# Routing's gate products in two PSUM banks, TensorE's turn in another order, blank tiles and tables made another way, and expert numbers loaded two per turn

**Profile.** One profiled execution on the slowest core, in us unless ns is written; L12 is line 12 of the kernel. 1 busy time (PEld: TensorE's weight loads), 2 busy tenths in 40 slices (PEclk: granted clock), 3 DMA queues, 4 the chain that ended last, 5 costly groups with the idle time before them and its releaser, 6 DMA issues. The chain is left out here.

```text
span 1220.3 us, 26234 instructions
## 1 busy us (share of the span) xinstructions
PE 917.9 (75%) x6849; PEld 581.5 (48%) x6850; DVE 745.2 (61%) x2398; ACT 608.0 (50%) x1340; POOL 786.5 (64%) x1171
## 2 busy tenths in 40 slices
PE   4577775389999999999998467787614897788780
PEld 1255554256666666666665255555412444444440
DVE  5248887446777777777776247777531565565561
ACT  6434554236666666666665245555302464554450
POOL 6267777657788788788786245776520465666665
PEclk9667776569999999999999569999955898998895
DMA  5000000134445544544443464431155122222210
GB/s 146 28 1 1 0 1 0 35 104 138 124 114 140 142 115 134 140 113 129 139 128 104 129 193 139 156 122 51 55 124 125 36 70 59 73 72 62 65 51 1
DMA packets 113693, 108.54 MB, mean 89 GB/s; under 512 B 13974, under 2 KB 106019, under 8 KB 113634
## 3 DMA queue, kind: packets, MB, share of 16 engines
q1 hardware_dynamic: 103746, 92.10, 26.9%
q0 software_dynamic: 6144, 12.71, 3.0%
q10 hardware_dynamic: 3744, 3.06, 1.2%
HBM read 32.02 MB, written 19.15 MB: 42 GB/s over the span
## 5 line engine op out<-in xcount | busy, mean ns | idle before, releaser
L755 ACT COPY second_sb<-s_ps 128x768 f32<-128x768 f32 x256 | 204.2, 798 | 118.4 <-PE s_ps L640 117.1
L706 DVE TENSOR_TENSOR prod<-s_ps,second_sb 128x768 f32<-128x768 f32 x256 | 232.8, 949 | 12.3 <-ACT second_sb L755 12.3
L737 POOL TENSOR_SCALAR_AFFINE_SELECT prod<-prod 128x512 f32<-128x512 f32 x256 | 162.5, 635 | 41.9 <-DVE prod L706 40.3
L698 DVE TENSOR_TENSOR rot_parts<-job_ps,rot_table 128x512 f32<-128x512 f32 x128 | 88.5, 691 | 125.6 <-PE job_ps L623 125.6
L623 PE MATMUL job_ps<-n_sb,wproj 128*128 (+1 forms) x512 | 154.1, 426 | 9.1 <-DVE rot_parts L698 8.2
L640 PE MATMUL s_ps<-queries,keys 32*128 32x256 f32 (+1 forms) x2048 | 147.8, 307 | 10.9 <-ACT second_sb L755 7.5
L640 PEld LDWEIGHTS s_ps<-queries,keys 32*128 32x128 f32 x2048 | 106.4, 189 | 84.8 <-ACT second_sb L755 67.1
L1370 POOL DMA_INDIRECT out<-final,taken x96 | 98.1, 1022 | 66.7 <-issue 39.2
L728 POOL TENSOR_TENSOR rot<-rot_parts 128x256 f32<-128x256 f32 x128 | 93.5, 730 | 63.1 <-DVE rot_parts L698 63.1
L653 PE MATMUL yT_ps<-prod,vpad 128*32 128x256 f32 (+1 forms) x2048 | 114.3, 343 | 12.7 <-POOL prod L737 12.7
L1318 PE MATMUL gu_ps<-w,xsT 128*128 x192 | 110.1, 657 | 0.0
(11 more groups left out here) (188 smaller groups left out, 1719.0 us busy)
## 6 DMA issues: line engine op xcount, KB each, us to landing
queries<-split SPq DMA_DIRECT2D x192, 128.0 KB, 2.4
keys<-split SPq DMA_DIRECT2D x192, 128.0 KB, 2.4
taken<-expert_rows SPq DMA_DIRECT2D x96, 129.5 KB, 2.1
x_sb<-in_L_attn_x SPq DMA_DIRECT2D x16, 256.0 KB, 2.9
xT<-n_sb SPq DMA_DIRECT2D x16, 256.0 KB, 2.4
yT<-n_sb SPq DMA_DIRECT2D x16, 256.0 KB, 2.6
w<-in_routed_gate SPq DMA_DIRECT2D x16, 256.0 KB, 3.5
w<-in_routed_up SPq DMA_DIRECT2D x16, 256.0 KB, 3.8
```

Source lines behind the costliest of these rows:

```text
L698: dve.tensor_tensor(parts[:, (k // 2) % 2, :, :], job_ps[:, :, :], table[:, :, :], ALU.mult).then_inc(job_out, 1)
L706: dve.tensor_tensor(prod[:, (k // 2) % 2, 2 * (k % 2):2 * (k % 2) + 2, 0:TRI], s1_ps[k % 2][:, :, 0:TRI], second[:, k % 2, :, :], ALU.mult ...
L737: pool.affine_select(tile, tile, pattern=[[0, 2 * J], [1, P]], compare_op=ALU.is_ge, fill=0.0, base=0, channel_multiplier=-1).then_inc(mas ...
L755: act.copy(second[:, k % 2, :, :], s2_ps[:, :, 0:TRI]).then_inc(second_out, 1)
```

**Old kernel.**

| what | value |
|---|---|
| median of three runs | 1223.23 us (1223.1 to 1228.2) |
| profiled execution, time | 1222.15 us |
| its span | 1220.3 us |
| routing, 790 to 880 us: busy PE, DVE, POOL, ACT | 67.75, 60.84, 59.10, 46.31 of 90 us |
| tables: product L1107, its sum L1108 | 1.23, 1.22 us |
| tables written (L1128 ends) | 899.70 us |
| last scatter of routing (L1139), start | 899.14 us |
| first write of a blank tile | 902.68 us |
| first load of an expert tile (L1269) | 926.35 us |
| bytes moved, 890 to 926 us | 151 GB/s |
| first store of expert rows (L1370), start | 956.51 us |
| granted TensorE clock, 966 to 1170 us | 0.91 to 0.96 |

**Reference program.**

```python
shared_out = _swiglu(x, shared_gate_w, shared_up_w, shared_down_w)
logits = x @ gate_w
topk_ids = jnp.argmax(logits, axis=-1)
topk_val = jnp.max(logits, axis=-1)
scores = jax.nn.sigmoid(topk_val)[:, None]
xs = x * scores
tokens_per_expert = jnp.zeros((E,), jnp.int32).at[topk_ids].add(1)
order = jnp.argsort(topk_ids)
sorted_x = xs[order]
g = _grouped_mm(sorted_x, routed_gate_w, tokens_per_expert)
u = _grouped_mm(sorted_x, routed_up_w, tokens_per_expert)
d = _grouped_mm(jax.nn.silu(g) * u, routed_down_w, tokens_per_expert)
inv = jnp.argsort(order)
routed_out = d[inv]
return (shared_out + routed_out).reshape(b, s, h)
```

**Change tried.** The gate product of the shared network goes to two PSUM banks, and the logits take over the bank of the transposed rows to make room. TensorE's turn runs gate 0, up 0 and gate 1 first, then the ranks, the output projection, up 1, the transposes, the shared down product and the logits. The hidden rows of the shared network are held twice. In the tables, the number of tiles ahead of each expert comes from a small TensorE product in place of a 32 x 32 product and a sum on VectorE. The blank tiles are written once the tables are there, without a wait for the scatters (that wait stands at the end of SyncE's program), with their rows read eight at a time. In the expert phase TensorE reads two expert numbers in each turn, and ScalarE runs the silu at the end of its turn. The diff, cut to its core:

```diff
-        earlier = sb("earlier", [P, NE, NE])
...
-        gate_sig = sb("gate_sig", [P, W])
+        gate_sig = sb("gate_sig", [P, 2, W])
         up_part = sb("up_part", [P, W])
-        shared_hidT = sb("d_hidT", [P, 2, W])
+        shared_hidT = sb("d_hidT", [P, 2, 2, W])
...
-        logits_ps = ps("logits_ps", [P, W])
+        logits_ps = n4T_ps
         rank_ps = ps("rank_ps", [P, TILES, P])
-        g_ps = ps("d_g", [P, W])
+        g_ps = [ps(f"d_g{i}", [P, W]) for i in range(2)]
...
         def write_tails(engine, half):
 
 
-            engine.wait_ge(tables_set, 1)
-            for p in range(2):
-                engine.wait_ge(scattered[p], NU // 2 * TILES * 16)
             mine = (NE + 1 - half + 1) // 2
             name = mybir.EngineType.Activation if half else mybir.EngineType.SP
             first = half * (NE + 1 - mine) + 2 * P
-            with engine.Fori(0, mine // 4, 1) as four:
-                for start in load_values(nc, name, tables[0:1, bass.ds(four * 4 + first, 4)], NROWS):
+            engine.wait_ge(tables_set, 1)
+            for some in range(0, mine, 8):
+                for start in load_values(nc, name, tables[0:1, first + some:first + min(some + 8, mine)], NROWS):
                     engine.dma_start(rows[bass.ds(start, P), :], blank[:, :].bitcast(FP32)).then_inc(tails_in[half], 16)
-            for n in range(mine // 4 * 4, mine):
-                start = load_values(nc, name, tables[0:1, first + n:first + n + 1], NROWS)[0]
-                engine.dma_start(rows[bass.ds(start, P), :], blank[:, :].bitcast(FP32)).then_inc(tails_in[half], 16)
             engine.wait_ge(tails_in[half], mine * 16)
...
             write_tails(sp, 0)
+            for p in range(2):
+                sp.wait_ge(scattered[p], NU // 2 * TILES * 16)
...
-                def gate_up(i):
-
-                    u = t - CHOOSE
-                    wait(pe, hid_done, 2 * u + i)
-                    pe.matmul(g_ps[:, :], lhsT=shared_w13[:, 0, i * P:(i + 1) * P], rhs=n4T[:, q, :], start=True, stop=True)
-                    pe.matmul(u_ps[:, :], lhsT=shared_w13[:, 1, i * P:(i + 1) * P], rhs=n4T[:, q, :], start=True, stop=True).then_inc(gu_done, 1)
+                c, p = t - CHOOSE, t - PLACE
+
+                def gate(i):
+
+                    wait(pe, hid_done, 2 * c + i - 1)
+                    pe.matmul(g_ps[i][:, :], lhsT=shared_w13[:, 0, i * P:(i + 1) * P], rhs=n4T[:, q, :], start=True, stop=True).then_inc(g_done, 1)
+
+                def up(i):
+
+                    wait(pe, part_done, 2 * c + i)
+                    pe.matmul(u_ps[:, :], lhsT=shared_w13[:, 1, i * P:(i + 1) * P], rhs=n4T[:, q, :], start=True, stop=True).then_inc(u_done, 1)
 
                 if hi == LOGITS:
                     pe.wait_ge(consts_in, CONSTS * 16)
                     pe.wait_ge(set_up, 2)
                     pe.wait_ge(shared_in, 48)
+                if lo <= CHOOSE <= hi:
+                    gate(0)
+                    up(0)
+                    gate(1)
                 if lo <= PLACE <= hi:
-                    u = t - PLACE
-                    pe.wait_ge(onehot_done, u + 1)
-                    wait(pe, picked_done, u)
-                    wait(pe, carry_done, u)
+                    pe.wait_ge(onehot_done, p + 1)
+                    wait(pe, picked_done, p)
...
-                    pe.wait_ge(hid_done, 2 * u + 2)
-                    wait(pe, shared_out, u)
-                    for k in range(TILES):
-                        for i in range(2):
-                            last = pe.matmul(s_ps[:, k * D:(k + 1) * D], lhsT=shared_hidT[:, i, k * P:(k + 1) * P], rhs=shared_w2[:, i, :],
-                                             start=(i == 0), stop=(i == 1))
-                    last.then_inc(shared_done, 1)
-                if lo <= CHOOSE <= hi:
-                    gate_up(0)
                 if lo == OUT:
                     pe.wait_ge(yT_in[par], (t - par) * 8 + 16)
                     wait(pe, z_n_done, t - 1)
                     for k in range(TILES):
                         last = pe.matmul(z_ps[par][:, k * D:(k + 1) * D], lhsT=yT[:, par, k * P:(k + 1) * P], rhs=wout[:, :], start=True, stop=True)
                     last.then_inc(z_done, 1)
+                if lo <= CHOOSE <= hi:
+                    up(1)
                 if lo <= LOGITS <= hi:
                     u = t - LOGITS
                     pe.wait_ge(n4_done, u + 1)
-                    wait(pe, n4T_sb, u)
+                    wait(pe, logits_read, u)
                     for k in range(TILES):
                         last = pe.transpose(n4T_ps[:, k * P:(k + 1) * P], n4[:, k * D:(k + 1) * D], ident[:, :])
                     last.then_inc(n4T_done, 1)
-                if lo <= CHOOSE <= hi:
-                    gate_up(1)
+                if lo <= PLACE <= hi:
+                    pe.wait_ge(hid_done, 2 * p + 2)
+                    wait(pe, shared_out, p)
+                    for k in range(TILES):
+                        for i in range(2):
+                            last = pe.matmul(s_ps[:, k * D:(k + 1) * D], lhsT=shared_hidT[:, par, i, k * P:(k + 1) * P], rhs=shared_w2[:, i, :],
+                                             start=(i == 0), stop=(i == 1))
+                    last.then_inc(shared_done, 1)
                 if lo <= LOGITS <= hi:
                     u = t - LOGITS
-                    wait(pe, logits_read, u)
                     pe.wait_ge(n4T_sb, u + 1)
                     for k in range(TILES):
-                        last = pe.matmul(logits_ps[:, k * NE:(k + 1) * NE], lhsT=n4T[:, par, k * P:(k + 1) * P], rhs=gate[:, :], start=True, stop=True)
+                        last = pe.matmul(logits_ps[:, k * NE:(k + 1) * NE], lhsT=n4T[:, par, k * P:(k + 1) * P], rhs=gate_w[:, :], start=True, stop=True)
                     last.then_inc(logits_done, 1)
             turns(pe, turn, NU, SKEW)
             pe.wait_ge(carry_done, NU)
             pe.wait_ge(picked_done, NU)
-            pe.matmul(rank_ps[:, 0, 0:NE], lhsT=ones_b[:, :], rhs=carry_b[:, (NU - 1 + CHOOSE) % 2, :], start=True, stop=True).then_inc(end_done, 1)
-            pe.wait_ge(step, 14)
+            at_end = (NU - 1 + CHOOSE) % 2
+            pe.matmul(rank_ps[:, 0, 0:NE], lhsT=ones_b[:, :], rhs=carry_b[:, at_end, :], start=True, stop=True)
+            pe.matmul(rank_ps[0:NE, 1, 0:1], lhsT=carry_b[:, at_end, :], rhs=ones_b[:, 0:1], start=True, stop=True).then_inc(end_done, 1)
+            pe.wait_ge(tiles_set, 1)
+            pe.matmul(z_ps[0][:, 0:NE], lhsT=tiles_b[:, :], rhs=before_b[0:NE, 0:NE], start=True, stop=True).then_inc(end_done, 1)
+            pe.wait_ge(step, 12)
...
                 def up_times_sig(i):
 
+                    dve.wait_ge(u_done, 2 * c + i + 1)
                     dve.wait_ge(sig_done, 2 * c + i + 1)
-                    dve.tensor_tensor(up_part[:, :], u_ps[:, :], gate_sig[:, :], ALU.mult).then_inc(part_done, 1)
+                    dve.tensor_tensor(up_part[:, :], u_ps[:, :], gate_sig[:, i, :], ALU.mult).then_inc(part_done, 1)
 
                 def hidden(i):
 
                     if i == 0:
-                        wait(dve, shared_done, c)
+                        wait(dve, shared_done, c - 1)
                     dve.wait_ge(part_done, 2 * c + i + 1)
-                    dve.tensor_tensor(shared_hidT[:, i, :], g_ps[:, :], up_part[:, :], ALU.mult).then_inc(hid_done, 1)
+                    dve.tensor_tensor(shared_hidT[:, q, i, :], g_ps[i][:, :], up_part[:, :], ALU.mult).then_inc(hid_done, 1)
...
+            dve.tensor_scalar(whole_of[:, :], rank_ps[0:NE, 1, 0:1], float(P - 1), None, ALU.add)
             link(dve.tensor_scalar(whole[:, :], count[:, :], float(P - 1), None, ALU.add))
+            dve.tensor_scalar(whole_of[:, :], whole_of[:, :], P.bit_length() - 1, None, ALU.logical_shift_right)
             link(dve.tensor_scalar(whole[:, :], whole[:, :], P.bit_length() - 1, None, ALU.logical_shift_right))
+            dve.tensor_copy(tiles_b[:, :], whole_of[:, :].to_broadcast([NE, P])).then_inc(tiles_set, 1)
+            dve.tensor_tensor(shifted[:, :], count[:, :], way[:, :], ALU.mult)
             link(dve.tensor_copy(tiles_of[:, :], whole[:, :]))
-            link(dve.tensor_tensor(products[:, :, :], earlier[:, :, :], tiles_of[:, :].unsqueeze(1).to_broadcast([P, NE, NE]), ALU.mult))
-            link(dve.reduce_sum(bases[:, :], products[:, :, :], axis=AX.X))
-            dve.tensor_tensor(last_of[:, :], bases[:, :], tiles_of[:, :], ALU.add)
-            dve.tensor_tensor(shifted[:, :], count[:, :], way[:, :], ALU.mult)
-            link(dve.tensor_tensor(origin[:, :], bases[:, :], way[:, :], ALU.mult))
             dve.tensor_tensor(tail[:, :], shifted[:, :], region[:, :], ALU.add)
+            dve.wait_ge(end_done, 2)
+            bases = z_ps[0][:, 0:NE]
+            dve.tensor_tensor(last_of[:, :], bases, tiles_of[:, :], ALU.add)
+            link(dve.tensor_tensor(origin[:, :], bases, way[:, :], ALU.mult))
...
```

(75 more changed lines are left out.)

**Predicted.** It took a ring of waits to bound routing, and TensorE's reads, then GpSimd's tile pairs, the expert phase. Savings of 11 us (routing), 4 us (tables, blanks) and about 20 us (expert phase) sum to 35 us: 1188 us, range 1170 to 1211.

**Effect.** New time over old: 0.9616, so faster.

The changed kernel takes 1176.86 us (median of four, 1176.2 to 1177.85), the kernel before 1223.16 us beside it: a ratio of 0.9616, 95% interval 0.9587 to 0.9645, so 46 us less. All ratios here compare fast runs; the one slow run among those reported (1281.09 us, in experiment 3) is left out of its ratio. The profiled execution has a span of 1174.8 us against 1220.3 us.

| stretch | before, us | after, us | less, us |
|---|---|---|---|
| start to the counts of the experts (copy of count) | 891.98 | 879.51 | 12.5 |
| counts to tables written | 7.72 | 5.20 | 2.5 |
| tables to first load of an expert tile | 26.65 | 24.56 | 2.1 |
| first load to first store of expert rows | 30.16 | 23.75 | 6.4 |
| first to last store | 253.27 | 231.33 | 21.9 |

What follows compares the result with a forecast made beforehand.

Steps and rivals of the forecast that it cites:

- The reads hide, but GpSimd gives a part back: Expert phase: two reads a turn hide behind the gate and up product; GpSimd's tile pairs limit the saving to about 20 us.
- two banks and a new order of TensorE's turn save 0.7 us a turn: Routing: products run back to back, down product uses the turn before's rows; 9.8 us a turn, 11 us over 16 turns.
- the new order helps: Routing: gate 0, up 0, gate 1 first, down product on earlier rows; part of the 0.7 us a turn, not priced alone.
- The wait that the forecast saw remain: Routing: ranks come after three products, VectorE's picking waits for them and up 1 waits for VectorE; no separate size given.
- The wait of the down product for hidden rows: Routing: the down product waits for the second hidden rows, part of the ring setting the 10.54 us turn; no separate size.
- Tables and blank tiles, 4 us: Between routing and expert phase: tables lose a product and sum of 2.45 us, blanks start without their 3 us wait; 4 us saved.
- the write's length stays: Blank tiles: DMA queues limit the write of the blanks, so its length does not change.
- The strongest way to slower: Expert phase: reads stop TensorE about 0.7 us in each of 96 turns and routing's new order gains nothing; about 1262 us.

Runs made afterwards that it cites:

- experiment 3: The changed kernel without GpSimd's power instruction in the expert phase, the variance itself standing in for its inverse root: 1144.74 us, ratio 0.9339.

**Why the prediction was right, and where its terms were off.**

The forecast was 1188 us, 35 us less; 1176.86 us were measured, 46 us less. In both the largest part lies in the expert phase, and its main cause is the reading of the expert numbers. TensorE had stood still about 4.2 us at the head of each pass of the loop while 21 numbers were read. With nothing changed but two reads a turn, the kernel took 1201.07 us against 1221.68 us, about 21 of the 46 us; with the 21 reads at the head of each pass put back into the changed kernel it took 1195.16 us, 18 us more, of which 14.7 us lie between the first store and the last and about 4 us ahead of the expert phase's first load, where nothing was changed.

Point by point:

- *The reads hide, but GpSimd gives a part back, so the stores take from 956.5 to about 1187 us.* Right: the stretch from the first to the last store was forecast at 230.5 us and measured at 231.3 us, 21.9 us less than before. (The forecast's own figures gave 23 us there, of which it counted 20.) GpSimd does set the pace: without its power instruction (the rest of the kernel as changed) the kernel took 1144.74 us, and most pairs of tiles 4.16 in place of 4.88 us.
- *The start of the expert phase.* This is the term that was missing from the sum. The silu's move to the end of ScalarE's turn was not priced at all. From the first load to the first store 6.4 us went, and with the silu back in its old place that stretch took 29.4 us again in place of 23.75. Beyond the first store the silu's place changed nothing (232.0 against 231.3 us), as GpSimd sets the pace there.
- *Routing: two banks and a new order of TensorE's turn save 0.7 us a turn, 11 us in all.* The size was close, but by luck. Up to the counts of the experts 12.5 us went: 0.62 us a turn make 9.3 us, and 4.0 us, which the forecast did not see, went while the pipeline filled (0.8 us were lost again behind the last turn). The step that failed is that the new order helps. The banks and the new order pull in opposite directions: with the banks, the doubled hidden rows and the old order the kernel took 1162.94 us, the counts came 27.9 us earlier than before the change, and the new order took 15.4 us of that back. The wait that the forecast saw remain was there, and it was the cost of the order: TensorE's second up product (up 1) waits for VectorE, which picks only after the ranks (18.1 us in eight turns; in the old order TensorE did not wait there). The wait of the down product for hidden rows, on which the forecast built in part, had been only 0.2 us a turn. A further cost was not foreseen: VectorE's copy of four token numbers took 1.55 us in the median beside GpSimd's work; moved to a later place, with the product behind it, it took 0.16 us and the kernel 1169.95 us.
- *Tables and blank tiles, 4 us.* Right in size: the tables took 5.20 in place of 7.72 us, and the first write of a blank tile began 0.94 us after the tables in place of 2.98 us. That the write's length stays was right too: 23.6 us from the first blank write to the first load (885.65 to 909.27), against 23.7 (902.68 to 926.35).

The terms left out (6.4 us) and those taken too low (1.5 us in routing, 2 us in the stores, the tables and blanks 0.6 us) make up 10.5 of the 11 us between 35 and 46. The strongest way to slower, reads that stop TensorE 0.7 us in each turn, did not come about: its idle time ahead of the down product for no visible reason fell to 1.9 us in 202 us. (By its own terms that case adds up to about 1264 us, not 1262.)

Left open: how much of the gain with the banks is due to the second bank, how much to the doubled hidden rows and how much to ScalarE's two sigmoids, which now follow each other, was not measured, nor what shortened the filling of the pipeline (the change also no longer loads a constant of 0.5 MB), nor what the change to tables and blank tiles does by itself beyond what the trace shows.

**What to carry to other kernels.**

Reads of table values into an engine's registers belong behind that engine's own long instructions, a few at a time, not at the head of a loop's body, where they add up to a visible stop. Before pricing such a stop, find the engine that is next in line: here the pace of GpSimd capped the gain, and an engine that holds work in hand bridges part of a stop. And a change that frees a buffer and one that reorders an in-order engine are two changes: price each, and place an instruction that waits for another engine behind work that this other engine does not need.

**What the runs showed of the hardware.**

A copy of 128 x 4 int32 on VectorE took 1.55 to 1.79 us in the ten turns in which GpSimd's sum of 128 x 512 elements ran beside it, and 0.16 to 0.41 us in the other six of the same kernel. The timeline of the changed kernel:

```profile
829.59 0.96 POOL L1149 DMA_INDIRECT expert_rows<-packed,place_at  x1 [0.30 <-issue]
830.10 1.78 DVE L1051 COPY packed<-token 128x4 int32<-128x4 int32 x1
830.57 1.27 POOL L1162 TENSOR_TENSOR x_sb<-x_sb,z_n 128x512 f32<-128x512 f32 x1
```

The copy ends at 831.88 us, with GpSimd's sum (831.84), and the profile counts the time in which it is held as VectorE's busy time. The Trainium skill, page "SBUF — State Buffer", section "Who interferes with whom", says that a copy can use a second pair of ports which VectorE shares with GpSimd, and that one of the two is then held for the other's whole instruction. The trace agrees: it shows the common end, and 0.16 us in the median where the copy was moved elsewhere. That the copy is recorded as started 0.47 us before the sum, beside GpSimd's scatter, and still ended with the sum is left open.

A read of one number from the table took 0.30 us on TensorE's queue, and 21 in one instruction 4.6 us, 0.22 us each. The Trainium skill, page "Runtime: NRT & Kernel Launch", section "Instruction fetch mechanics", gives about 200 ns for each register loaded from HBM, even in bulk. The table here lies in SBUF, and the trace agrees for many numbers in one read; for a read of one the measured 0.30 us decides.
